# fp32 message rows and fp32 one-hots in a graph kernel's three edge loops, with ScalarE scaling the rows of the weighted sum

### What does this kernel compute?

```python
# layer 0: relational mean
deg = segment_sum(ones, dst)
hw  = einsum('nd,rdf->rnf', features, weight_r)          # 8 relations
M   = segment_sum(hw[etype, src] / deg[dst][:, None], dst)
out = where(deg > 0, relu(0.2 * features + 0.8 * M), features)

# layer 1: attention
hc    = tanh(concat([feat[src], feat[dst]]) @ W_attn.T + b_attn)
e     = hc @ w_out
ex    = exp(e - segment_max(e, dst)[dst])
z     = segment_sum(ex / segment_sum(ex, dst)[dst] * feat[src], dst)

# layers 2 and 3: Chebyshev gates, then out = segment_sum(edge_val * (x @ weight)[edge_col], edge_row)
```

### What was edited?

The three bf16 parts are gone. A gathered row stays fp32, with a 65th column of ones for the count; it is now the stationary operand, and an fp32 one-hot of 128 columns is the moving one, so the sums lie in PSUM with features on partitions and nodes on columns. After the loop they are copied to SBUF and turned back by 25 matmuls with the identity. In the look-up, one-hots and table are fp32 too. In the weighted sum ScalarE writes each tile's row, scaled by its weights, into the ring of rows.

```diff
             def add_up(key):
...
                         for u in range(H):
-                            there = acc[:, bass.ds(at[u] * D, 2 * D)]
                             for w in range(2):
-                                hot = onehot[h][:, u, w * P:(w + 1) * P]
-                                for k in range(3):
-                                    m = pe.matmul(there[:, w * D:(w + 1) * D], hot,
-                                                  parts[h][:, u, k * D:(k + 1) * D],
-                                                  start=False, stop=False, skip_group_check=True)
-                                m = pe.matmul(counts_there[:, 3 * w:3 * w + n], hot, what,
+                                m = pe.matmul(node_sums[:, bass.ds(at[u] * P + w * P, P)], rows[h][:, u, :],
+                                              onehot[h][:, u, w * P:(w + 1) * P],
                                               start=False, stop=False, skip_group_check=True)
                             if key == "rel":
+                                if u % (H // 2) == H // 2 - 1:
+                                    m.then_inc(rows_free[key], 1)
...
+            def turn_nodes(k):
+                pe.wait_ge(sums_by_act, (k + 1) * (MAIN // 2 + 1))
+                pe.wait_ge(sums_by_dve, (k + 1) * (MAIN // 2))
+                for b in range(NB):
+                    c = b // PER_BANK * BANK + b % PER_BANK * D1
+                    t = pe.matmul(acc[:, c:c + D1], sums_t[0:D1, b * P:(b + 1) * P], ident[0:D1, 0:D1],
+                                  start=True, stop=True, skip_group_check=True)
...
             def look_up(key):
...
                             for w in range(2):
-                                for part in range(3):
-                                    m = pe.matmul(work[2 + h][:, u * D:(u + 1) * D],
-                                                  onehot_t[h][:, w, u * P:(u + 1) * P],
-                                                  there[:, (3 * w + part) * D:(3 * w + part + 1) * D],
-                                                  start=(w == 0 and part == 0), stop=False, skip_group_check=True)
+                                m = pe.matmul(work[2 + h][:, u * D:(u + 1) * D], onehot_t[h][:, w, u * P:(u + 1) * P],
+                                              there[:, w * D:(w + 1) * D], start=(w == 0), stop=False, skip_group_check=True)
...
+            def copy_rows():
+                with act.Fori(0, IT) as it:
                     for h in range(2):
+                        act.wait_ge(slot_free["agg"], it * 2 + h + 1)
+                        for u in range(H):
+                            t = bass.ds(it * (2 * H) + (h * H + u), 1)
+                            o = act.activation(rows[h][:, u, :], edge_rows[:, t, :].rearrange("p a c -> p (a c)"), ACT.Copy,
+                                               scale=weight_e[:, t])
+                        o.then_inc(rows_copied, 1)
...
+            def weighted_hots():
+                with dve.Fori(0, IT) as it:
+                    for h in range(2):
+                        dve.wait_ge(slot_free["agg"], it * 2 + h + 1)
+                        for u in range(H):
+                            col = bass.ds(it * (2 * H) + (h * H + u), 1)
+                            o = dve.tensor_scalar(onehot[h][:, u, :], iota_bf[:, :], col_local[:, col], None, ALU.is_equal)
+                        o.then_inc(onehot_ready["agg"], 1)
```

More of the change, by code:

```diff
@@ L251, in gnn_kernel @@
         row_ring = [rings[:, 2 * HOT + h * ROW:2 * HOT + (h + 1) * ROW] for h in range(2)]
-        part_ring = [rings[:, 2 * (HOT + ROW) + h * PART:2 * (HOT + ROW) + (h + 1) * PART] for h in range(2)]
         rows2 = [carve(row_ring[h], 0, [H, 2 * D])[0] for h in range(2)]
-        rows = [carve(row_ring[h], 0, [H, D])[0] for h in range(2)]
+        rows = [rows2[h][:, :, 0:D1] for h in range(2)]
         msg = [carve(rings, RINGS - (h + 1) * H * D, [H, D])[0] for h in range(2)]
         rest = [carve(rings, RINGS - (h + 3) * H * D, [H, D])[0] for h in range(2)]
-        parts = [carve(part_ring[h], 0, [H, 3 * D], BF16)[0] for h in range(2)]
         onehot, onehot_lo, onehot_hi, hi_parts = [], [], [], []
@@ L262, in gnn_kernel @@
             at = 0
-            for kept, shape in ((onehot, [H, 2 * P]), (onehot_lo, [H, P]), (onehot_hi, [H, NB]), (hi_parts, [H, 3 * NB])):
+            view, at = carve(hot_ring[h], at, [H, 2 * P])
+            onehot.append(view)
+            for kept, shape in ((onehot_lo, [H, P]), (onehot_hi, [H, NB]), (hi_parts, [H, 3 * NB])):
                 view, at = carve(hot_ring[h], at, shape, BF16)
@@ L284, in gnn_kernel @@
         above = sb("above", [P, 1])
[L287 to L297, removed]
+        acc = ps("acc", [P, 8 * BANK])
+        banks = [acc[:, i * BANK:(i + 1) * BANK] for i in range(8)]
+        work = banks[4:8]
+        assert MAIN == 6 and (NB + 1) * P <= (MAIN + 1) * BANK and (NB + 1) % GT * P + 3 * NB <= BANK
+        node_sums = acc[0:D1]
+        degree_bank, dup_bank = work[2], work[3]
+        degree_at = (NB + 1) * P - MAIN * BANK
+        table_banks = [*banks[0:4], *banks[6:8]]
         raw_cleared = sem("raw_cleared")
@@ L332, in gnn_kernel @@
         onehot_ready = {k: sem(f"onehot_ready_{k}") for k in [*sum_passes, "att"]}
[L333 to L336, removed]
         rows_free = {k: sem(f"rows_free_{k}") for k in passes}
         sums_taken = {k: sem(f"sums_taken_{k}") for k in sum_passes}
+        dups_read = sem("dups_read")
+        rows_copied = sem("rows_copied")
+        sums_by_act = sem("sums_by_act")
+        sums_by_dve = sem("sums_by_dve")
+        nodes_turned = sem("nodes_turned")
         keys_stored = sem("keys_stored")
@@ L614, in _, with gather @@
             pool.memset(same_flags[:, TC * P:TC * P + 1], 0.0).then_inc(consts_ready, 1)
-            def gather(key, table, ring, width, stores):
+            def gather(key, table, ring, width, stores, shares):
                 pool.wait_ge(table_stored[key], 16 * stores)
@@ L639, in _ @@
             pair_val = dup_val[:, 2 * H:]
-            gather("rel", relation_rows.rearrange("n (r f) -> (n r) f", r=R), rows, D, 5)
+            pool.wait_ge(ones_ready, 2)
+            gather("rel", relation_rows.rearrange("n (r f) -> (n r) f", r=R), rows, D, 5, 2)
             pool.wait_ge(zeroed, 16 * ZERO_STEPS)
@@ L643, in _ @@
             scatter(0, EARLY)
-            gather("att", attention_rows, rows2, 2 * D, 1)
+            gather("att", attention_rows, rows2, 2 * D, 1, 1)
             scatter(EARLY, T)
-            pool.wait_ge(slot_free["agg"], FREED)
+            pool.wait_ge(nodes_turned, 2)
             for k in range(SPANS - 1):
@@ L676, in copy_indices, with feed_relations @@
                 act.activation(idx_ring[h][:, :], index[:, bass.ds(it * (2 * H) + h * H, H)], ACT.Copy).then_inc(sem, 1)
-            def split_messages(key, index=None):
-                if index is not None:
+            def feed_relations():
+                for h in range(2):
+                    copy_indices(idx_rel, 0, h, idx_copied["rel"])
+                with act.Fori(0, IT - 1) as it:
                     for h in range(2):
-                        copy_indices(index, 0, h, idx_copied[key])
-                def step(it, last):
+                        act.wait_ge(gathered["rel"][h], (it + 1) * (16 * H))
+                        copy_indices(idx_rel, it + 1, h, idx_copied["rel"])
@@ new lines, in copy_rows, with take_sums @@
+                        for u in range(H):
[3 more added lines that the diff above has]
+                        o.then_inc(rows_copied, 1)
+            def take_sums(key):
+                act.wait_ge(slot_free[key], FREED)
+                for i in range(0, MAIN + 1, 2):
+                    w = min(BANK, NODES - i * BANK)
+                    act.activation(sums_t[0:D1, i * BANK:i * BANK + w], banks[i][0:D1, 0:w], ACT.Copy).then_inc(sums_by_act, 1)
@@ L800, in clear_sums, with add_up @@
                 if wait is not None:
-                    pe.wait_ge(wait, 1)
-                for i in range(ACC_BANKS):
+                    pe.wait_ge(wait, 2)
+                for i in range(MAIN + 1):
                     m = clear(banks[i])
-                    if i >= ACC_BANKS - 2:
+                    if i >= MAIN - 1:
                         m.then_inc(slot_free[key], 1)
-            def add_up(key, counted):
+            def add_up(key):
                 with pe.Fori(0, IT) as it:
@@ L986, in _ @@
             pe.wait_ge(attn_w_taken, 1)
[L987 removed]
             clear_sums("rel")
[L989 removed]
+            add_up("rel")
+            turn_nodes(0)
             turn(0, Hn, 2)
[L992 removed]
+            pe.wait_ge(dups_read, 2 * IT + 2)
             for g in range(NG):
@@ L1136, in layernorm @@
                 dve.tensor_single_scalar(Hn[:, :, :], sq[:, :, :], 0.0, ALU.max).then_inc(h_ready, 1)
-            def split():
```

(54 more changed lines are left out.)

175 lines of the change are left out of this document (65 added, 110 removed).

### What did one profiled run look like?

How to read it: one execution, slowest core, us unless ns; L and a number is a source line. 1 busy time by engine, 2 the same in 40 slices (tenths; PEclk the granted TensorE clock), 3 DMA queues, 4 the chain that set the end, 5 groups by cost and what they waited for, 6 DMA issues and landing times.

```text
span 2948.9 us, 40094 instructions
## 1 busy us (share of the span) xinstructions
PE 1377.3 (47%) x11885; PEld 936.9 (32%) x11895; DVE 966.1 (33%) x2677; ACT 279.0 (9%) x527; POOL 1252.7 (42%) x1281
## 2 busy tenths in 40 slices
PE   3344344434432555555553001000488868787655
PEld 2233343333331343334332000000366653333212
DVE  5453454444462222222221001200355560002644
ACT  2000000000000111111110000000111110001000
POOL 2555545555455666665657777777000000000000
PEclk8555555555555555555555555555555559999778
DMA  5343433434301222222221000000000017889899
GB/s 178 98 127 104 128 101 99 125 107 131 95 11 51 64 62 62 62 61 62 64 59 30 1 1 1 1 1 1 0 0 0 0 71 305 318 332 299 155 211 203
DMA packets 189640, 278.67 MB, mean 94 GB/s; under 512 B 45486, under 2 KB 146922, under 8 KB 183210
## 3 DMA queue, kind: packets, MB, share of 16 engines
q1 hardware_dynamic: 149546, 236.95, 27.0%
q0 software_dynamic: 40064, 41.32, 5.9%
HBM read 221.87 MB, written 56.29 MB: 94 GB/s over the span
## 4 chain that ended last, share of the span: by engine, by line
issue 37%; PE 30%; another core or an unknown queue 12%; DVE 10%; DMA 7%; SPq 3%; DVEq 1%; ACT 0%; POOL 0%; POOLq 0%
PE acc L822 11%; PE work L853 8%; DMA big<-pairs_by_src 6%; PE acc L862 3%; SPq L483 2%; PE acc L825 2%; PE work L862 2%; DVE rings L1204 1%; DVE rings L1206 1%; DVE big L1222 1%; DVE big L1536 1%; DMA rings<-local_rows 1%; DVE rings L1174 1%; DVE work L1168 1%
## 5 line engine op out<-in xcount | busy, mean ns | idle before, releaser
L822 PE MATMUL acc<-rings 128*128 128x64 bf16 x4992 | 529.8, 237 | 524.6 <-issue 441.9
L625 POOL DMA_INDIRECT rings<-relation_rows,idx_ring x416 | 403.9, 971 | 413.4 <-issue 170.4
L853 PE MATMUL work<-attend_mem,rings 128*128 x2496 | 359.6, 230 | 392.9 <-issue 370.4
L625 POOL DMA_INDIRECT rings<-attention_rows,idx_ring x416 | 409.0, 983 | 261.0 <-issue 127.2
L822 PEld LDWEIGHTS acc<-rings 128*128 128x128 bf16 x4992 | 316.5, 116 | 604.9 <-issue 573.5
L636 POOL DMA_INDIRECT pairs_by_src<-dup_val,idx_by_src x416 | 428.8, 1031 | 152.3 <-issue 130.4
L853 PEld LDWEIGHTS work<-attend_mem,rings 128*128 128x128 bf16 x2496 | 257.1, 104 | 494.9 <-issue 444.3
L1410 DVE TENSOR_TENSOR rings<-work,rings 128x512 f32<-128x512 f32 x52 | 35.9, 690 | 610.9 <-remote 430.8
L1204 DVE TENSOR_SCALAR rings<-iota_bf,col_local 128x256 bf16<-128x256 bf16 x832 | 213.8, 290 | 14.7 <-DVE work L1168 10.5
L825 PE MATMUL acc<-ones_bf,rings 128*128 128x1 bf16 x832 | 157.4, 189 | 63.7 <-issue 63.7
L825 PE MATMUL acc<-stage_mem,rings 128*128 x832 | 156.2, 188 | 41.6 <-issue 41.6
(11 more groups left out here) (279 smaller groups left out, 1456.3 us busy)
## 6 DMA issues: line engine op xcount, KB each, us to landing
big<-pairs_by_src SPq DMA_DIRECT2D x50, 1536.0 KB, 9.5
pairs_by_src<-zeros SPq DMA_DIRECT2D x25, 1792.0 KB
big<-pairs_by_src SPq DMA_DIRECT2D x72, 512.0 KB, 14.5
big<-key_rows SPq DMA_DIRECT2D x52, 512.0 KB
rings<-local_rows SPq DMA_DIRECT2D x52, 256.0 KB
big<-pairs_by_src SPq DMA_DIRECT2D x10, 1280.0 KB, 8.1
rings<-relation_rows,idx_ring POOLq DMA_INDIRECT x416
pairs_by_src<-dup_val,idx_by_src POOLq DMA_INDIRECT x416
```

What stands on the lines that cost most here:

```text
L625: pool.indirect_dma_start(ring[h][:, u, 0:width], None, table, bass.IndirectOffsetOnAxis(ap=idx_ring[h][:, u:u + 1], axis=0),).then_inc(ga ...
L822: m = pe.matmul(there[:, w * D:(w + 1) * D], hot, parts[h][:, u, k * D:(k + 1) * D], start=False, stop=False, skip_group_check=True)
L853: m = pe.matmul(work[2 + h][:, u * D:(u + 1) * D], onehot_t[h][:, w, u * P:(u + 1) * P], there[:, (3 * w + part) * D:(3 * w + part + 1) * ...
```

### What were the times without the change?

| | before |
|---|---|
| time, median of 3 | 2950.3 us |
| profiled execution, its own time | 2950.73 us |
| its span | 2948.9 us |
| TensorE matmul busy | 1377.3 us (47%), 11,885 instructions |
| TensorE weight load busy | 936.9 us (32%) |
| VectorE busy | 966.1 us (33%) |
| ScalarE busy | 279.0 us (9%) |
| GpSimd busy | 1252.7 us (42%) |
| mean granted TensorE clock | 0.57 |

### What was expected?

Three loops hold 1963 of 2949 us, with TensorE short of instructions more than of speed and GpSimd's gathers a floor. 2950 - 135 (first loop) - 40 (look-up) - 100 (weighted sum) + 15 (added work) = 2690 us, range 2540 to 2860.

### What happened to the run time?

Run time went down by 10.3%.

The kernel with the change takes 2650.03 us, the median of 8 runs (2641.47 to 2659.36); the kernel before took 2952.67 us beside it. The ratio is 0.8975, with a 95% interval of 0.8958 to 0.8991, so 10% less. The profiled execution has a span of 2650.5 us, against 2948.9 us.

What follows compares the result with a forecast made beforehand.

Steps and rivals of the forecast that it cites:

- The first loop: First loop: a step of 16 tiles falls from 29.2 to 24 us, with some starving left: minus 135 us.
- the gathers as a floor: First loop: a gather takes 0.97 us plus 0.41 us issue gaps, so GpSimd needs 22 us a step.
- 53 tiles: Weighted sum: at 1 us an instruction, TensorE does some 53 tiles instead of 13 under the scatters.
- The price of a matmul: First loop: fp32 matmuls of 128 columns take about 0.34 us at the low clock; 32 plus 32 small fit in 18 us.
- The look-up: Look-up: 24.7 us a step before, with the same floor from GpSimd: minus 40 us.
- The weighted sum: Weighted sum: remaining 363 tiles at 0.87 us (low clock) or about 0.6 (raised clock); minus 100 us taken.
- good case: Weighted sum: denser work raises the clock, 128 columns take 0.28 us and a tile about 0.6 us.
- The added work: Copying seven banks and turning 25 blocks, twice, with little else running: plus 15 to 20 us.
- The splitting of the table: Added work: removing the splitting of table and weights pays for part of the copying and turning.
- The way to the other side: Low clock, loads not overlapping: weighted sum 160 us longer, first loop gains nothing, look-up loses 30; about 3120 us; slower 0.09.
- ScalarE as the one that scales: Weighted sum: ScalarE's eight small copies a half, at over 0.21 us each, stay below TensorE's time.

### Why was the prediction right, and where it was not?

The forecast was 2690 us, from 2540 to 2860; measured are 2650.03 us. It lies inside the range, 40 us below the forecast, most of which is the weighted sum.

**The main cause.** By the profiled executions the change saves 298 us, and 265 of them in two places.

In the weighted sum, after the scatters, a tile of edges takes 0.435 us and not 0.78. What is left of the loop then takes 197 us for 390 tiles, where it took 341 us for 403, and copying and turning the sums back adds 12 us: 132 us less.

Two things changed together. The granted clock is 1.00 and no longer 0.50, while TensorE runs the new fp32 matmuls of 128 columns without a gap; and a tile has half the matmul records (4, not 8). With the fp32 matmuls cut in two, at 8 records, the clock stayed at 1.00 and a tile took 0.66 us. At the low clock the new form should have gained nothing: in the first loop, a tile's two fp32 matmuls hold TensorE for 0.89 us at the low clock, and the same tile with one more matmul starts every 0.96 us there and every 0.50 us at the full clock.

In the kernel before, one added matmul with zeros a tile lifted the clock from 0.50 to over 0.90 and left the time as it was (ratio 1.0004). The Trainium skill, "TensorE: Matmul & The Clock Gate", Part 1, says that the throttled state is the default and that activity releases it; the rise under added zeros agrees with that. What share of the 0.35 us a tile is the clock's depends on the form it is taken in: 0.12 us by the cut fp32 matmuls, some 0.2 by an estimate for the old form (0.79 us with the zeros, less the 0.22 that they hold TensorE).

In the first loop the gain is 133 us, since GpSimd, whose gathers set its floor, waits 89 us for buffers and indices and not 240. Starting from the kernel before, leaving out the matmuls of two of the three parts took 59 us off the loop; leaving out the split as well, with its steps between ScalarE and VectorE, took off another 47; 27 us were not isolated. By the kernels' own times the first two are 46 and 64 us, so each share is good to some 15 us. Putting the old number of records back into the kernel after cost only 24 us of the loop. So the shares depend on the side from which they are taken: in the new form TensorE waits 188 us for rows, and that slack hides most of a longer stream.

**The first loop: 135 us forecast, 133 measured.** The forecast took a step of 16 tiles from 29.2 to 24 us; from first gather to first scatter it went from 30.4 to 25.3. It rested on the gathers as a floor and on a TensorE short of instructions. The floor held, though it was put at 22 us a step: the 170 us of "issue" that went into it hold 48 us before the first gather, and without them it is 20 us. Of the shorter stream, 24 us of the loop are shown from the one side and 59 from the other. The forecast gave nothing to the hand-overs of the split that vanish, which are worth 47 us when taken from the kernel before. That the sum came within 2 us is therefore partly luck.

Under the scatters 53 tiles were forecast in place of 13, at 1 us an instruction; the 103 records there are about 26 tiles, and with 104 loads in 219 us the 1 us held. The price of a matmul was off too: 0.34 us was the duration of one record, and a tile's two matmuls in fact take four records, 0.89 us at the low clock and not 0.68. In the first loop's sum the fp32 matmuls thus make 14 us a step at the low clock and not 11, which still fits beside the gathers: a tile with one small matmul started every 0.96 us, 15.4 us a step.

**The look-up: 40 us forecast, 30 measured.** GpSimd waited 118 us for buffers and indices before and almost none after, but 79 us more stand under "issue" after, and the gathers take 9 us longer. No run took the look-up apart, so what share the shorter stream has (four records a tile, not six) is not shown.

**The weighted sum: 100 us forecast, 130 measured**, or 142 without the 12 us of turning the sums back, which the forecast counts apart. The term was a mixture of a clock that stays low (0.87 us a tile) and one that rises (0.6 us). It rose, to 1.00 from about 30 us after the last scatter on, as the forecast said it might. Its good case comes to 350 - 363 x 0.6 = 132 us, and that this lies near the measured time is luck, for its errors cancel in part. It had 27 tiles too many done under the scatters, and the tile after them took 0.435 us, not 0.6, since records follow each other faster than the 0.28 us that one of them lasts.

**The added work: 15 to 20 us forecast.** Copying and turning the sums takes 12 us at the end of the weighted sum (from 2109.4 to 2121.4 us). At the end of the first loop the turning runs beside GpSimd's scatters, in a stretch that stayed at 83 us. The splitting of the table is gone from that stretch; whether it paid for the turning was not tried.

**The way to the other side** was the low clock with loads that don't overlap, at 3120 us. The clock's part of it was real: the look-up stayed at 0.50 throughout, and of the three loops it gained least.

**ScalarE as the one that scales** was said to stay below TensorE's time, and it does: 2.0 us for eight copies beside 3.5 us. Moving the scaling back to VectorE gives a ratio of 0.8965 beside 0.8975, no difference. Freeing rows once a half and not twice costs nothing either (0.8948).

### What carries over to other kernels?

And where a producer such as GpSimd is the floor of a loop, count the hand-overs that stand between the end of a buffer's use and its release: without the split's, GpSimd waited 120 us for buffers and indices and not 173.

### What did the runs show of the hardware that was not expected?

- TensorE nearly stops while GpSimd issues its scatters, one every 1.34 us. 103 matmul records took 219 us, 169 of them put down to "issue"; with 368 scatters left out, the weighted sum began 30 us after the last gather and not 291, all its 416 tiles took 184.58 us, and the kernel 2172.85 us, 477 less. So the scatters cost more than the change saved. What in TensorE's stream is held up was not shown.
- Added work was free by way of the clock: 416 matmuls of 512 columns with zeros gave a ratio of 1.0004, at a granted clock of 0.90 to 0.98 and not 0.50.
- Gathers take 1030 ns each in the new first loop and 971 ns in the old. Why was not tried.
